# Attention's first loads moved into the node stage, and GpSimd's constants of the output stage set behind a low part

### Which function is being tuned?

```python
xn = _layernorm(x)
x = x + gnn(xn, edge_weight, W, b, src, dst) + mix(xn, wq, wk, wv, wo, rf)
x = x + ffn(_layernorm(x))

# mix: attention with random features, 16 heads of 64
Q, K, V = heads(xn @ wq.T), heads(xn @ wk.T), heads(xn @ wv.T)
Qf, Kf = phi(Q, rf), phi(K, rf)      # [cos, sin] of x.rf, times exp(-|x|^2/2)
out = (Qf @ (Kf.T @ V)) / max(Qf @ sum(Kf), 1e-6)
return out @ wo.T
```

### What does the change do?

Three weight tensors, the random features and three of the turned tiles are loaded by the sync engine ahead of the node stage's last two tiles, into buffers that both stages share. The node stage no longer waits for the stores of y at its end; attention waits for them at its own. Two more buffers hold tiles of x (five, not three), over the space of `qt`. ScalarE and VectorE do K's weights, then the ten tiles, then the other weights and the random features. In the node stage the split GNN weights and one pair of turned tiles lie in the wide buffer of the later stages. In the output stage GpSimd waits for the first low part of VectorE behind its first small memset.

```diff
+class Early:
+    def __init__(self, nc, ctx):
+        self.w_raw = ctx.enter_context(nc.sbuf_tensor("a_wraw", [P, 3, D], F32))
+        self.qf = ctx.enter_context(nc.sbuf_tensor("a_qf", [P, 2, 4, 500], F32))
+        self.vt = ctx.enter_context(nc.sbuf_tensor("a_vt", [P, N], F32))
...
+        self.rf_in = self.qf[:, 0, 0, 0:256].rearrange("p (m a d) -> p m a d", m=2, a=2)
+        self.x_in = ([self.qf[:, s, 2:4, :].rearrange("p f n -> p (f n)") for s in range(2)]
+                     + [self.vt[:, 0:KD * TR]])
 # node_stage
+        w_hi = wide[:, 0:part].rearrange("p (k n) -> p k n", k=KD)
+        w_lo = wide[:, part:2 * part].rearrange("p (k n) -> p k n", k=KD)
-        xt = [sb(f"n_xt{s}", [P, 2, KD, TR], F32R) for s in range(2)]
+        xt = [xt_even, sb("n_xt1", [P, 2, KD, TR], F32R)]
...
-            with sp.Fori(0, NT // 2) as i:
+            def two_tiles(i):
...
+            with sp.Fori(0, NT // 2 - 1) as i:
+                two_tiles(i)
+            for m in (1, 2, 0):
+                sp.dma_start(early.w_raw[:, m, :], qkv[m][0]).then_inc(early.s_raw[m], 16)
+                if m == 1:
+                    for a in range(2):
+                        sp.dma_start(early.rf_in[:, :, a, :], rf.rearrange("(m p) d -> p m d", p=P)
+                                     ).then_inc(early.s_rf, 16)
+            for t in range(3):
+                sp.wait_ge(s_xs[t % 2], 16 * (t // 2 + 2))
+                sp.dma_start(early.x_in[t], xt_scr[t, :, :]).then_inc(early.s_x[t], 16)
+            two_tiles(NT // 2 - 1)
...
-                sp.wait_ge(s_ys[s], (NT // 2 + 1) * 16)
 # attention_stage
+        turned = qt[:, :, :].rearrange("p a n -> p (a n)").bitcast(F32)
+        x_in = early.x_in + [turned[:, s * KD * TR:(s + 1) * KD * TR] for s in range(2)]
...
-            for m in (1, 2, 0):
-                sp.dma_start(w_raw[:, m, :], (wq, wk, wv)[m][0]).then_inc(s_raw[m], 16)
-            sp.dma_start(rf_in[:, :, 0, :], rf.rearrange("(m p) d -> p m d", p=P)).then_inc(s_rf, 16)
-            sp.dma_start(rf_in[:, :, 1, :], rf.rearrange("(m p) d -> p m d", p=P)).then_inc(s_rf, 16)
-            for t in range(NT):
-                if t >= 3:
-                    sp.wait_ge(s_xl, t - 2)
-                sp.dma_start(x_in[t % 3], xt_scr[t, :, :]).then_inc(s_x[t % 3], 16)
+            for t in range(3, NT):
+                if t >= 5:
+                    sp.wait_ge(s_xl, t - 4)
+                sp.dma_start(x_in[t % 5], xt_scr[t, :, :]).then_inc(s_x[t % 5], 16)
...
+            for s in range(2):
+                sp.wait_ge(early.s_ys[s], (NT // 2 + 1) * 16)
 # attention_stage, ScalarE (VectorE's low parts follow in the same order)
-            for m in (1, 2, 0):
-                w_high(None, m)
+            w_high(None, 1)
+            for t in range(NT):
+                act.wait_ge(s_x[t % 5], 16 * (t // 5 + 1))
+                nc.scalar.activation(xa[:, 0, :, t * TR:(t + 1) * TR], x_in[t % 5].rearrange("p (k n) -> p k n", k=KD),
+                                     ACT.Copy).then_inc(s_xh, 1)
+            act.wait_ge(s_cst, 9)
+            w_high(None, 2)
             act.wait_ge(s_bd, 1)
             nc.scalar.activation(bd[:, 0, :], bd32[:, :], ACT.Copy).then_inc(s_bd, 1)
...
+            w_high(None, 0)
 # output_stage, GpSimd
             nc.gpsimd.memset(zero[:, :], 0.0).then_inc(s_cst, 1)
+
+            pool.wait_ge(s_olo, 1)
             nc.gpsimd.iota(iota_t[:, :, :].bitcast(I32), pattern=[[0, CPT], [1, NT]], base=0,
```

More of the change, by code:

```diff
@@ L38, with node_stage @@
 LN_EPS = 1e-5
-def node_stage(nc, x, edges, dst_rows, gnn_w, y_scr, xt_scr, at_scr):
+class Early:
[3 more added lines that the diff above has]
+        self.vt = ctx.enter_context(nc.sbuf_tensor("a_vt", [P, N], F32))
+        self.s_raw = [ctx.enter_context(nc.semaphore(f"a_weights_loaded{m}")) for m in range(3)]
+        self.s_rf = ctx.enter_context(nc.semaphore("a_rf_loaded"))
+        self.s_x = [ctx.enter_context(nc.semaphore(f"a_x_loaded{s}")) for s in range(5)]
+        self.s_ys = [ctx.enter_context(nc.semaphore(f"n_y_stored{s}")) for s in range(2)]
+        self.rf_in = self.qf[:, 0, 0, 0:256].rearrange("p (m a d) -> p m a d", m=2, a=2)
+        self.x_in = ([self.qf[:, s, 2:4, :].rearrange("p f n -> p (f n)") for s in range(2)]
+                     + [self.vt[:, 0:KD * TR]])
+def node_stage(nc, x, edges, dst_rows, gnn_w, y_scr, xt_scr, at_scr, qkv, rf, early, wide):
     with ExitStack() as ctx:
@@ L57, in node_stage @@
         ident = sb("n_ident", [P, P], F32)
+        part = KD * D
+        w_hi = wide[:, 0:part].rearrange("p (k n) -> p k n", k=KD)
+        w_lo = wide[:, part:2 * part].rearrange("p (k n) -> p k n", k=KD)
+        xt_even = wide[:, 2 * part:2 * part + 2 * KD * TR].rearrange("p (a k n) -> p a k n", a=2, k=KD)
         xin_p = [sb(f"n_xin{s}", [P, D], F32) for s in range(2)]
@@ L61, in node_stage @@
         xn = [sb(f"n_xn{s}", [TR, D], F32) for s in range(2)]
-        xt = [sb(f"n_xt{s}", [P, 2, KD, TR], F32R) for s in range(2)]
+        xt = [xt_even, sb("n_xt1", [P, 2, KD, TR], F32R)]
         xraw = [sb(f"n_xraw{s}", [P, KD, TR], F32) for s in range(2)]
         w_raw = [sb(f"n_wraw{s}", [P, D], F32) for s in range(2)]
-        w_hi = sb("n_whi", [P, KD, D], F32R)
-        w_lo = sb("n_wlo", [P, KD, D], F32R)
         ysb_p = [sb(f"n_y{s}", [P, D], F32) for s in range(2)]
@@ L131, in node_stage @@
         s_ye = sem("n_y_evacuated")
-        s_ys = [sem(f"n_y_stored{s}") for s in range(2)]
+        s_ys = early.s_ys
         s_xr = sem("n_xt_copied")
@@ L172, in _ @@
                                  xraw[s][:, :, :].rearrange("p k n -> p (k n)")).then_inc(s_xs[s], 16)
-                    nxt = sp.snap((i * 2 + s + 2) % NT)
+                    nxt = sp.snap((i * 2 + s + 2) % NT) if not isinstance(i, int) else (i * 2 + s + 2) % NT
                     sp.wait_ge(s_xn, i * 2 + s + 1)
@@ L506, with attention_stage @@
 Z_MIN = 1e-6
-def attention_stage(nc, xt_scr, wq, wk, wv, rf, o_scr, wide, wo):
+def attention_stage(nc, xt_scr, wq, wk, wv, rf, o_scr, wide, wo, early):
     with ExitStack() as ctx:
@@ L519, in attention_stage @@
         wo_t = wide[:, 0:2 * KD * D].rearrange("p (a k n) -> p a k n", a=2, k=KD)
-        w_raw = sb("a_wraw", [P, 3, D], F32)
+        w_raw = early.w_raw
         wt = sb("a_wt", [P, 3, 2, KD, P], F32R)
@@ L523, in attention_stage @@
         kt = sb("a_kt", [P, 2, N], F32R)
-        vt = sb("a_vt", [P, N], F32)
+        vt = early.vt
         sq = sb("a_sq", [P, N], F32)
@@ L530, in attention_stage @@
         kh = [sb(f"a_kh{s}", [TR, 2, 2 * M], F32R) for s in range(2)]
-        qf = sb("a_qf", [P, 2, NF, 500], F32)
-        rf_in = qf[:, 0, 0, 0:4 * DH].rearrange("p (m a d) -> p m a d", m=2, a=2)
+        qf = early.qf
+        rf_in = early.rf_in
         bd32 = qf[:, 1, :, :].rearrange("p f n -> p (f n)")[:, 0:2 * M]
@@ L537, in attention_stage @@
               for s in range(2)]
-        x_in = [qf[:, s, 2:4, :].rearrange("p f n -> p (f n)") for s in range(2)] + [vt[:, 0:KD * TR]]
+        turned = qt[:, :, :].rearrange("p a n -> p (a n)").bitcast(F32)
+        x_in = early.x_in + [turned[:, s * KD * TR:(s + 1) * KD * TR] for s in range(2)]
         vl = sb("a_vl", [TR, NT, 2, DV], F32R)
@@ L556, in attention_stage @@
         acc = [ctx.enter_context(nc.psum_tensor(f"a_psa{s}", [P, 512], F32)) for s in range(2)]
-        s_x = [sem(f"a_x_loaded{s}") for s in range(3)]
+        s_x = early.s_x
         s_xh = sem("a_x_high")
         s_xl = sem("a_x_low")
-        s_rf = sem("a_rf_loaded")
-        s_raw = [sem(f"a_weights_loaded{m}") for m in range(3)]
+        s_rf = early.s_rf
+        s_raw = early.s_raw
         s_cst = sem("a_const")
@@ L773, in _ @@
         def _(act):
-            act.wait_ge(s_cst, 9)
             def w_high(j, m, again=False):
@@ L965, in read @@
                                             vh[:, t0:t0 + nt, :, 0:DH].bitcast(F32), ALU.subtract).then_inc(s_vl, 1)
-            for m in (1, 2, 0):
-                w_low(None, m)
+            w_low(None, 1)
+            for t in range(NT):
+                dve.wait_ge(s_xh, t + 1)
+                nc.vector.tensor_tensor(xa[:, 1, :, t * TR:(t + 1) * TR], x_in[t % 5].rearrange("p (k n) -> p k n", k=KD),
+                                        xa[:, 0, :, t * TR:(t + 1) * TR].bitcast(F32), ALU.subtract).then_inc(s_xl, 1)
+            w_low(None, 2)
             dve.wait_ge(s_cst, 9)
@@ L978, in _ @@
             nc.vector.tensor_tensor(bd[:, 1, :], bd32[:, :], bd[:, 0, :].bitcast(F32), ALU.subtract).then_inc(s_bd, 1)
[L979 to L982, removed]
+            w_low(None, 0)
             for piece in START:
@@ L1973, in graph_layer @@
     x1_scr = scratch("x1_scr", (NT, P, D))
-    node_stage(nc, x, edges, dst_rows, gnn_w, y_scr, xt_scr, at_scr)
     with ExitStack() as ctx:
         wide = ctx.enter_context(nc.sbuf_tensor("a_x", [P, 2 * KD * N], F32R))
```

(5 more changed lines are left out.)

### What did one profiled run look like?

One profiled execution on the slowest core, in us unless ns is written; L12 is line 12 of the kernel. 1 busy time (PEld: TensorE's weight loads), 2 busy tenths in 40 slices (PEclk: granted clock), 3 DMA queues, 4 the chain that ended last, 5 costly groups with the idle time before them and its releaser, 6 DMA issues. The chain is left out here.

```text
span 1609.5 us, 28907 instructions
## 1 busy us (share of the span) xinstructions
PE 1394.9 (87%) x9668; PEld 1110.7 (69%) x9669; DVE 985.0 (61%) x1946; ACT 719.6 (45%) x1112; POOL 146.8 (9%) x254
## 2 busy tenths in 40 slices
PE   1898988948999999999999999999859995799993
PEld 1676776736786877868778687786758874566662
DVE  6777767745638476483764837548456666655553
ACT  3333232344545655465554665556420006555453
POOL 4443443400000000000000000000010000000000
PEclk9999999978999999998999999999569997999997
DMA  4212122160001010000100001001134546222121
GB/s 139 86 65 100 61 87 74 61 225 27 1 21 35 0 55 0 26 29 0 55 0 26 29 13 42 0 26 69 53 113 158 161 161 239 77 84 78 60 71 51
DMA packets 50743, 106.88 MB, mean 66 GB/s; under 512 B 16562, under 2 KB 31154, under 8 KB 50324
## 3 DMA queue, kind: packets, MB, share of 16 engines
q1 hardware_dynamic: 50708, 106.43, 19.4%
HBM read 74.17 MB, written 32.25 MB: 66 GB/s over the span
## 5 line engine op out<-in xcount | busy, mean ns | idle before, releaser
L1127 PE MATMUL a_psg<-a_x,a_wt 128*128 128x500 f32 (+1 forms) x1728 | 389.7, 374 | 17.3 <-DVE a_x L981 12.0
L1127 PEld LDWEIGHTS a_psg<-a_x,a_wt 128*128 128x128 f32 x1728 | 300.6, 199 | 83.5 <-issue 27.3
L842 ACT ACTIVATE a_qf<-a_r 125x512 f32<-125x512 f32 (+2 forms) x176 | 102.9, 585 | 177.1 <-PE a_psa L1224 114.5
L1224 PEld LDWEIGHTS a_psa<-a_kv,a_qf 128*125 128x125 f32 x1280 | 161.2, 207 | 9.1 <-issue 7.4
L1224 PE MATMUL a_psa<-a_kv,a_qf 128*125 128x65 f32 x1280 | 162.0, 289 | 4.8 <-ACT a_qf L843 4.8
L379 DVE TENSOR_SCALAR n_ohs<-n_iotas,n_edget 125x1256 bf16<-125x1256 int16 x236 | 130.7, 554 | 46.0 <-issue 29.8
L993 DVE SCALAR_TENSOR_TENSOR a_r<-a_u,a_psf 125x512 f32<-125x512 f32 (+2 forms) x176 | 110.5, 628 | 50.7 <-ACT a_u L831 49.3
L831 ACT ACTIVATE a_u<-a_psf,a_cround 125x512 f32<-125x512 f32 (+2 forms) x176 | 107.5, 643 | 61.0 <-PE a_psf L1167 40.5
L466 PE MATMUL n_psa<-n_ohd,n_ohs 125*128 125x75 bf16 x2320 | 105.4, 204 | 24.9 <-DVE n_ohd L382 19.6
L1466 PE MATMUL o_pso<-a_x,o_oh 128*125 128x512 f32 x480 | 116.9, 403 | 7.0 <-DVE o_oh L1384 7.0
L843 ACT ACTIVATE a_qf<-a_u,a_cquarter 125x512 f32<-125x512 f32 (+2 forms) x176 | 117.1, 665 | 0.0
(11 more groups left out here) (262 smaller groups left out, 2098.8 us busy)
## 6 DMA issues: line engine op xcount, KB each, us to landing
a_x<-at_scr SPq DMA_DIRECT2D x12, 625.0 KB, 8.7
at_scr<-n_at SPq DMA_DIRECT2D x50, 125.0 KB, 1.9
n_xin<-in_x_dram SPq DMA_DIRECT2D x12, 512.0 KB, 4.2
o_x<-in_x_dram SPq DMA_DIRECT2D x12, 512.0 KB, 4.0
a_x<-x_scr SPq DMA_DIRECT2D x12, 512.0 KB, 4.2
o_of<-o_scr SPq DMA_DIRECT2D x12, 500.0 KB, 5.8
y_scr<-n_y SPq DMA_DIRECT2D x10, 512.0 KB, 2.7
a_wraw<-in_wk_dram SPq DMA_DIRECT2D x10, 512.0 KB, 3.2
```

The source lines that it names most:

```text
L842: nc.scalar.activation(sin_out, rb[n % 2][0:rows, 0:size], ACT.Sin, scale=-TWO_PI)
L1127: ins = nc.tensor.matmul(bank[:, 0:size], wt[:, m, pw, k, :], xa[:, px, k, o:o + size], start=(n == 0), stop=(n == MM - 1))
L1224: ins = nc.tensor.matmul(acc[h][0:TR, i * DV:(i + 1) * DV], qf[:, h, f, i * TR:(i + 1) * TR], kv[:, h, f, :], start=(f == 0), stop=(f == N ...
```

### How long did it take before?

| what | value |
|---|---|
| median of 3 runs | 1609.15 us |
| the profiled execution: its time, its span | 1611.27 us, 1609.5 us |
| TensorE busy, mean granted clock | 87%, 0.922 |
| VectorE, ScalarE, GpSimd busy | 61%, 45%, 9% |
| DMA, mean over the span | 66 GB/s |
| 280 to 325 us (end of node stage): PE busy, clock, DMA share | 37.88 us, 0.95, 0.19 |
| 325 to 385 us (start of attention): PE busy, clock, DMA share | 36.19 us, 0.78, 0.41 |
| 1145 to 1170 us (end of attention): PE busy, clock | 18.03 us, 0.50 |
| 1170 to 1300 us (into the output stage): PE busy, clock | 116.90 us, 0.89 |
| store of one window (at_scr), 125 KB, issue to landing | 1.9 us |
| load of one tile of x, 512 KB, issue to landing | 4.2 us |
| GpSimd's eight constants in the output stage | 1183.98 to 1190.59 us |

### What did the forecast say?

Around the change, TensorE was taken to wait for preparation ahead of attention's first product. The sum was 1609.15 - 13.5 + 1.9 = 1597.5, given as 1598 us, range 1591 to 1604.

### Faster or slower?

New time over old: 0.9955, so close to no change.

The changed kernel takes 1603.69 us (median of 10 runs, 1598.23 to 1608.24) against 1609.38 for the kernel before (10 runs). The ratio is 0.9955 with a 95% interval of 0.9934 to 0.9976: 7.2 us faster, 3.9 to 10.6. The forecast was 1598, about 11 us faster. The profiled execution took 1602.33 us, its span is 1600.6 us, its mean granted clock 0.924 (before: 0.922), and TensorE is busy for 1400.6 us (88%).

What follows compares the result with a forecast made beforehand.

Steps and rivals of the forecast that it cites:

- Attention begins 1.2 us earlier, without the wait for the store of y: Start of attention: no wait for y's last store, so the stage begins near 325.1 us, 1.2 us earlier.
- Weights and three tiles present, first product 7.3 us into the stage: Attention's start: after 1.1 us on ScalarE and 6.1 on VectorE, the product starts near 332.4, 11.8 us earlier.
- The wait between the chunks of K goes: Attention, K's product: five buffers give VectorE the eighth tile before the first chunk ends, removing a 1.74 us wait.
- the hand-over, the earlier product and the wait in the middle: Node stage's end to K's product in attention: the gains there, together 13.5 us.
- The early loads cost the node stage nothing: Node stage: 3 MB of early loads fall between stores whose buffers have about 8 us of slack; nothing charged.
- The strongest counter-case: Node stage and attention: early loads hold window stores about 7.4 us, half clock costs near 12 more: 1617; slower 0.04.
- The output stage loses 1.9 us: Output stage: first product 1.65 us earlier, but GpSimd's chain ends later and the histogram product starts 1.7 to 1.9 later.
- some us either way: Clock after the shifted gap: may move the time by some us either way; no term in the sum.

### Why was the prediction right in the main and wrong in the output stage?

**The main cause of the measured outcome.** The change is two changes of opposite sign. The new start of attention takes 16.2 us off the path: 12.2 by the loads issued in the node stage, 2.7 by the new order and the two more buffers, 1.3 at the hand-over from the node stage. Putting GpSimd's constants behind VectorE's low part gives back 5.2 us in the output stage: 2.2 by the later start of the first histogram product, 3.1 by TensorE's half clock behind the hole that the wait leaves in its stream. With only GpSimd's wait taken out again the kernel measured 1593.47 us; with it, 1603.69; with the wait as the only edit of the old kernel, 1617.53 against 1609.97. With only the early loads issued late again it measured 1612.29.

**Forecast and measurement.** The prediction said 1598 us in a range of 1591 to 1604; the measured 1603.69 lies 0.3 us inside that range. It gave 0.80 to a gain of over 0.5% and 0.16 to a change within 0.5%; the measured gain is 0.45%, with an interval that reaches to both sides of 0.5%.

**Attention begins 1.2 us earlier, without the wait for the store of y: right.** From y's last piece to the stage's first instruction 4.84 us became 3.54.

**Weights and three tiles present, first product 7.3 us into the stage: right.** It was 6.92 (before: 17.88). The chain was the one forecast: ScalarE's 1.06 us, then VectorE's five low parts. With the loads issued at the stage's start instead it was 15.21, so it is the loads, far more than the order or the buffers.

**The wait between the chunks of K goes: right, and more was gained.** The 72 matmuls took 15.22 us in one row; before they took 17.49 from first to last (361.72 - 344.23). On top, V's product took 13.92 us, where it had taken 15.47; the stretch that holds it ran at a granted clock of 1.00, where it was 0.91 (first row before, second row after; the columns are stretch, us, busy us and instructions of PE, PEld, DVE, ACT and POOL, the granted clock, DMA share, GB/s):

```profile
362.00:380.00 18.00, 17.54 (x92) 15.33 (x93) 0.42 (x1) 3.14 (x6) 0.00 (x0) 0.91 0.00 1
344.20:361.00 16.80, 16.06 (x94) 14.20 (x94) 0.42 (x1) 3.38 (x6) 0.00 (x0) 1.00 0.07 25
```

The prediction had 13.5 us for the hand-over, the earlier product and the wait in the middle; the traces show 16.2. Of the 2.7 between them the faster stretch with V's product, which it had no term for, makes 1.6.

**The early loads cost the node stage nothing: right, as far as one profile of each kernel shows.** From the first turned tile to y's last piece the changed kernel took 281.97 us. The kernels without early loads took 282.10 to 284.56, those with them 281.97 to 284.26. The loads did hold a window store: GpSimd waited once for a late one, 1.0 to 1.3 us, in each of the three profiles with early loads and in none of the three without. That left no mark on the stage's length. The strongest counter-case, 1617 us by stalled window stores, did not occur.

**The output stage loses 1.9 us: the step that failed, by its size.** It measured 5.2. The prediction had the wait right: the low part 1.20 us and not 2.85, GpSimd's chain ending 13 us into the stage, the histogram late (by 2.18 us, from 21.69 to 23.87 us into the stage). The idle time is longer than that delay, 4.33 us, because TensorE came to the gap some 2 us earlier than before: its first product started 1.3 us earlier and took 13.04 us and not 14.06. The prediction stopped at the wait. TensorE came out of it at half clock: the histogram took 3.60 us and not 1.99, the next product 12.87 and not 11.42, another 3.1 us. The prediction spoke of the clock only as some us either way and put no term into the sum. With 18 matmuls that nobody needs put into the gap, the clock stayed at 1.00, the histogram took 2.04, the product 11.43. The Trainium skill, "TensorE: Matmul & The Clock Gate", section "What's actually happening", says that the throttled rate is the default and activity lifts it, and knows two rates, 1.2 and 2.4 GHz. These rows agree: 0.50 behind the gap, 1.00 behind the filled one.

**Why the low part is slower beside GpSimd.** The low part takes 2.85 us when a GpSimd cast of 1.85 us runs beside it, and 1.20 alone; the cast takes 1.85 or 1.86 us either way. The Trainium skill, "GPSIMD Engine Reference", section "1. Specifications", says that GpSimd's SBUF interfaces are shared with VectorE, with contention when VectorE's instruction has two SBUF inputs, as this subtraction has; the 1.65 us are in accord. So the edit did remove a real cost of 1.65 us; it paid with GpSimd's whole chain of 6.4 us, which had been hidden under the stage's first loads.

**What is luck, and what is left.** The traces' structural terms (-16.2, -0.3 and +5.2) make -11.3, close to the 11 us forecast; but that is a gain under-rated by 2.7 us and a loss under-rated by 3.3, which nearly cancel. The measured change is 7.2 us (3.9 to 10.6). The profiled execution had 3.0 us less up to y's last piece. Of these, 2.3 lie ahead of the first turned tile, where the profile of the old kernel waited 8.07 us for one load of the GNN's weights and the profiles of the five other kernels 5.7, the old kernel with GpSimd's wait among them; so most of this is that profile's own. Two stretches gave back 5.4: the eight passes of attention 3.8 and feed-forward 1.6. Both hold the same work. A pass takes 98.8 us or, with the clock down for a while, up to 101.8; the old kernel's profile has one long pass of seven, the change's two of 101.8 and one of 100.3. Two pairs of slices of the changed kernel, the first pair from the pass of 101.8 us, the second from the next, of 98.7; the second slice of each begins 40 us into its pass (columns as above):

```profile
472.00:482.00 10.00, 9.25 (x48) 6.08 (x47) 9.76 (x14) 7.11 (x12) 0.00 (x0) 1.00 0.34 116
...
512.00:522.00 10.00, 10.00 (x40) 7.71 (x40) 3.69 (x7) 6.89 (x11) 0.00 (x0) 0.79 0.00 0
```

```profile
574.00:584.00 10.00, 9.25 (x47) 5.92 (x46) 9.76 (x14) 6.94 (x12) 0.00 (x0) 0.99 0.33 116
...
614.00:624.00 10.00, 10.00 (x55) 8.18 (x54) 4.76 (x9) 6.17 (x10) 0.00 (x0) 0.95 0.00 0
```

From the first pass's store to the second's it is 101.8 or 101.9 us in the four kernels with the new start of attention, and 98.8 or 98.9 in the two with the old one, so part of this seems to belong to the change: in the changed kernel without GpSimd's wait, and in the one with the filled gap, the passes take 801.2 us in all, against 800.0. Why the clock falls there is not shown. Feed-forward took 280.4 and 280.7 us in two kernels with GpSimd's wait and 278.9 and 278.6 in the pair without, but 279.5 with the wait and the filled gap and 277.8 with the wait and late loads. One profile each doesn't settle whether the wait costs anything there. The times leave it open too: GpSimd's wait costs 5.2 to 5.5 us in the output stage, and 7.6 to 10.2 by the medians or 7.1 to 8.7 by the ratios to the old kernel, whose intervals are 3 to 4 us to each side.

### What carries over to other kernels?

Loads that the next stage needs first are nearly free in the last part of a stage whose DMA queues are at a fifth of their time: 3 MB there took 12 us off attention's start, and held one store of that stage by 1.0 to 1.3 us. Before a side engine's preparation is put behind a step that it slows, compare the overlap that is saved (1.65 us) with the whole chain that moves (6.4 us) and ask who waits at its end. Where the wait ends in a hole of some us in TensorE's stream, price what comes behind the hole at the lower clock as well: here 4.3 us of idle time cost another 3.1.

### What did the runs show of the hardware?

- Useless work made the kernel's stretch shorter: 18 extra matmuls (4.36 us) in a gap of 4.33 us saved 3.2 us of 41.9.
- The cast on GpSimd and the subtraction on VectorE did not share the slow-down: beside each other the subtraction took 2.85 us instead of 1.20, the cast 1.85 against 1.86 alone.
- The granted clock can be below 1.00 in a slice in which TensorE is shown busy for 10.00 of 10 us (0.79 in one pass, 0.95 at the same place of the next), and the passes then differ by 3.1 us with the same instructions.
- Where such falls come moved with the start of the passes: the second pass took 98.8 or 98.9 us in the two kernels with the old start of attention, and 101.8 or 101.9 in the four that reached it 6 to 19 us earlier. The cause is not shown.
